# VectorE's score sums of graph k+1 moved in front of its statistics of graph k-1, in a two-layer graph kernel

**Profiler page.** How to read it: one execution, slowest core, us unless ns; L and a number is a source line. 1 busy time by engine, 2 the same in 40 slices (tenths; PEclk the granted TensorE clock), 3 DMA queues, 4 the chain that set the end, 5 groups by cost and what they waited for, 6 DMA issues and landing times.

```text
span 449.2 us, 8081 instructions
## 1 busy us (share of the span) xinstructions
PE 406.2 (90%) x2542; PEld 361.6 (80%) x2542; DVE 349.7 (78%) x949; ACT 244.3 (54%) x519; POOL 275.0 (61%) x462
## 2 busy tenths in 40 slices
PE   6899999999999999999999999999999999999751
PEld 5788888888889888888888888889888888888641
DVE  2667888888889888888888888788888888787742
ACT  3446566655555666555556655554666555556330
POOL 1154567666666676666667766666676666666543
PEclk9899999999999999999999999999999999999987
DMA  8835434434342444344334433343344322310001
GB/s 221 151 62 89 84 82 88 91 83 88 70 86 64 88 95 88 81 77 84 74 79 86 95 83 83 72 92 68 78 94 88 82 57 56 72 47 26 23 23 47
DMA packets 150329, 35.91 MB, mean 80 GB/s; under 512 B 132240, under 2 KB 149776, under 8 KB 150288
## 3 DMA queue, kind: packets, MB, share of 16 engines
q1 hardware_dynamic: 149040, 34.23, 35.9%
q10 hardware_dynamic: 1248, 1.18, 0.9%
HBM read 27.00 MB, written 8.39 MB: 79 GB/s over the span
## 4 chain that ended last, share of the span: by engine, by line
PE 53%; DVE 16%; ACT 10%; issue 10%; DVEq 4%; POOL 2%; POOLq 2%; DMA 1%; SPq 1%
PE go_ps L668 20%; PE vh_ps L668 19%; PE e_ps L668 10%; DVE g_lo L427 5%; ACT xwx L347 5%; DVE bn L458 4%; DVEq L459 4%; ACT g_hi L290 4%; DVE mv L461 3%; PE ta_ps L676 3%; PE u_ps L700 2%; DMA adjs<-in_adj 1%; POOLq L223 1%; SPq L161 1%; POOL res L259 1%
## 5 line engine op out<-in xcount | busy, mean ns | idle before, releaser
L219 POOL TENSOR_TENSOR ln_shift<-mv,minus_one 128x2 f32<-128x2 f32 x64 | 12.5, 196 | 92.1 <-DVE mv L461 91.9
L290 ACT ACTIVATE u_hi<-u_ps 128x512 fp32r<-128x512 f32 x32 | 19.2, 600 | 81.8 <-DVE scores L560 81.8
L427 DVE TENSOR_TENSOR g_lo<-go_ps,g_hi 128x256 fp32r<-128x256 f32 x64 | 27.1, 424 | 40.9 <-ACT g_hi L290 40.2
L215 POOL TENSOR_TENSOR v_lo<-v,v_hi 128x512 fp32r<-128x512 f32 x32 | 41.4, 1294 | 27.5 <-ACT v_hi L290 27.5
L215 POOL TENSOR_TENSOR et_lo<-et,et_hi 128x512 fp32r<-128x512 f32 x32 | 41.4, 1293 | 18.9 <-ACT et_hi L290 18.9
L347 ACT ACTIVATE xwx<-go_ps 128x256 f32<-128x256 f32 x64 | 24.5, 382 | 50.1 <-PE go_ps L668 50.1
L222 POOL TENSOR_TENSOR ln_rstd<-ln_var,minus_half 128x2 f32<-128x2 f32 x64 | 44.3, 692 | 9.4 <-issue 0.4
L668 PE MATMUL go_ps<-g_lo,at_hi 128*128 128x258 f32 x128 | 28.3, 302 | 23.0 <-DVE g_lo L427 23.0
L458 DVE BATCH_NORM_STATS2 bn<-y 128x6 f32<-128x256 f32 x128 | 47.0, 410 | 0.2 <-issue 0.2
L668 PE MATMUL vh_ps<-w_lo,xt_hi 128*128 128x512 f32 x128 | 42.9, 417 | 0.2 <-DVE v L581 0.2
L668 PEld LDWEIGHTS go_ps<-g_lo,at_hi 128*128 128x128 f32 x128 | 19.4, 188 | 29.3 <-issue 29.3
(11 more groups left out here) (97 smaller groups left out, 1199.4 us busy)
## 6 DMA issues: line engine op xcount, KB each, us to landing
x<-in_x SPq DMA_DIRECT2D x32, 256.0 KB, 3.0
adjs<-in_adj SPq DMA_DIRECT2D x128, 64.0 KB, 2.5
result<-res SPq DMA_DIRECT2D x32, 256.0 KB, 2.1
xs<-in_x SPq DMA_DIRECT2D x120, 64.0 KB, 2.5
wk<-in_L_gnn_Wk ACTq DMA_DIRECT2D x2, 256.0 KB, 7.1
wcat<-in_L_gnn_W SPq DMA_DIRECT2D x1, 512.0 KB, 5.2
bk<-in_L_gnn_bk SPq DMA_DIRECT2D x1, 384.0 KB, 6.7
wv<-in_L_gnn_Wv ACTq DMA_DIRECT2D x1, 256.0 KB, 3.7
```

What stands on the lines that cost most here:

```text
L215: nc.gpsimd.tensor_tensor(dst, src, hi.bitcast(f32), ALU.subtract).then_inc(finished, 1)
L290: nc.scalar.activation(dst, src, ACT.Copy).then_inc(finished, 1)
L427: nc.vector.tensor_tensor(dst, src, hi.bitcast(f32), ALU.subtract).then_inc(finished, 1)
```

**Starting point.**

- time, median of 3 runs: 451.76 us (449.08 to 452.48)
- profiled execution, its own time: 450.99 us
- profiled execution, span: 449.2 us
- granted TensorE clock, mean: 0.987 of full speed
- TensorE (PE) busy: 406.2 us, 90%
- VectorE (DVE) busy: 349.7 us, 78%
- GpSimd (POOL) busy: 275.0 us, 61%
- ScalarE (ACT) busy: 244.3 us, 54%

**Computes.**

```python
def _L0_gnn_ref(X, A, Wv, bv, aw, ab, Wk, bk):
    Xw = X @ Wv + bv
    sj = Xw @ aw[:d, 0]
    si = Xw @ aw[d:, 0]
    e = leaky_relu(sj[:, None, :] + si[:, :, None] + ab[0], negative_slope=0.2)
    alpha_matrix = A * exp(e)
    transition = alpha_matrix / (sum(alpha_matrix, axis=-1, keepdims=True) + 1e-12)
    for k in range(3):
        H = H + Xk @ Wk[k] + bk[k]
        Xk = einsum('bij,bjd->bid', transition, Xk)
    return relu(H)

def _L1_gnn_ref(x, adj, W):
    agg = einsum('bij,bjf->bif', adj, x) / maximum(sum(adj, axis=-1, keepdims=True), 1e-6)
    return relu(einsum('bnf,of->bno', concatenate([x, agg], axis=2), W))

x = layernorm(x + _L0_gnn_ref(x, adj, ...))
x = layernorm(x + _L1_gnn_ref(x, adj, W))
```

**Change tried.** In each steady iteration of VectorE's program `score_sums(k + 1)` (one small addition that reads `u_ps` after the product u is done, and whose result releases ScalarE's u_hi) stands in front of the two statistics instead of behind them. The other engines' programs are unchanged.

```diff
@@ -594,9 +594,9 @@
                 transpose_x(k + 3)
                 first_sum(k - 1)
                 low_g(k - 2, 0)
+                score_sums(k + 1)
                 first_statistics(k - 1)
                 second_statistics(k - 3)
-                score_sums(k + 1)
                 low_g(k - 2, 1)
                 low_u(k + 1)
                 row_inverse(k)
```

**Estimate beforehand.** TensorE, busy 90% of the span, was taken as the bound; 0.55 to 0.65 us for each of 31 pauses gave 17 to 20 us, and 451.8 less 18 gave 434.0 us, between 429 and 443.

**Effect.** The edit saved 5.0% of the run time.

| | before | changed |
|---|---|---|
| time, median | 452.12 us, 4 runs (449.08 to 453.21) | 428.99 us, 4 runs (426.95 to 430.77) |
| profiled execution, its own time | 450.99 us | 428.02 us |
| profiled execution, span | 449.2 us | 426.2 us |
| granted TensorE clock, mean | 0.987 | 0.985 |
| TensorE busy | 406.2 us, 90% | 401.8 us, 94% |

The ratio is 0.9497, with a 95% interval of 0.9431 to 0.9564: the change made the kernel 23.1 us faster.

A forecast was written before the change was run, and what follows sets the result against it.

The forecast's parts named there:

- The cause: VectorE's statistics delay the score sums, so ScalarE's u_hi and go copies run late; TensorE idles 23.0 us before the adjacency product.
- The size: Whole kernel: 17 to 20 of the 23.0 us idle before the adjacency product come back, 451.8 less 18 gives 434.
- that gain of one pause: TensorE before the adjacency product: 0.55 to 0.65 us back for each of 31 pauses; a shorter pause gives only itself.
- A remainder: TensorE before the adjacency product: g_lo from about 224.1 to 224.5, TensorE resumes near 224.65, about 0.2 us idle left.
- three pauses too many: TensorE before the adjacency product: all 31 pauses, 23.0 us in all, were counted as ones the change shortens.
- The new wait of VectorE: VectorE waits for u until about 221.65, spends 0.13 on the sums; the statistics move back by about 0.5 us.
- A small step: First statistics' result reaches GpSimd about 0.5 us later; ScalarE uses it only behind other copies.
- The way to a slower kernel: VectorE's wait for u makes its order the pace: 0.5 us in each of 29 iterations, about 466 us; slower: chance 0.02.

**Why the prediction was right on the cause and short on the size.**

- **The cause was right, and is shown.** The forecast was that score sums made late by VectorE's statistics held up ScalarE's u_hi (the high part of the product u), behind which its copies of the second half of go (the second layer's product) stood, and that TensorE paused for the g_lo that followed (the low part of go, which VectorE makes from those copies). The pause went from 23.0 us (31 times) to 4.1 us (3 times). With VectorE's order left as before and only ScalarE's u_hi moved behind those copies, the kernel took 429.01 us (the kernel before took 450.66 beside it), the same as the change's 428.99. So the main cause of the 23.1 us is that on ScalarE, which works in program order, an operation that waited for a late input stood in front of one whose input was ready. That the scores became ready earlier is worth nothing by itself: in that kernel they were as late as before.
- **The size was off, by 5 us.** 434 us was forecast, with a lower bound of 429; the median came at 428.99, on that bound and not inside it with room. The gain was forecast as 18 us, by 0.55 to 0.65 us for each of 31 pauses, and measured as 23.1 us. The term that failed is that gain of one pause. From the first to the last of the score transposes the changed kernel is 22.6 us shorter (391.6 to 369.0), which is 0.81 us in each of 28 steady iterations. Three things are in it:
  - *A remainder that wasn't there.* After the change, TensorE was to stay idle about 0.2 us an iteration, since VectorE's own order would end last. That was worked out from one iteration, in which the two statistics took 2.31 us (221.26 to 223.57; the forecast put the end near 223.45) and TensorE stood idle 0.94 us. Only one more of the 28 is like it; in the other 26 of the kernel before the statistics took 2.03 us and the idle time was 0.64 to 0.66 us. In the changed kernel the statistics take 2.02 us in 26 iterations (223.21 to 225.23 in one) and end with ScalarE's g_hi (225.19), so nothing of the pause is left. In the two where they take 2.35 and 2.38 us VectorE does end last, and TensorE still loses 0.2 us, of which 0.08 and 0.09 us are shown as idle. So the forecast's remainder is right for these two alone.
  - *Time lost in a pause that the idle row does not show.* Matmuls follow each other here every 0.12 us while each is shown as about 0.28 us long, so in a pause the last one still counts as busy for a while. In the usual iteration of the kernel before, 0.93 us passed between the last matmul's start and the next one's, where the changed kernel has 0.14 us: 0.79 us lost, 0.65 shown. The hidden part is 0.14 us a pause. From the first to the last of the score transposes the changed kernel is 22.6 us shorter, of which 18.6 us was idle time and 4.0 us busy time, with the same matmuls; 28 times 0.14 us is 3.9 us. With one VectorE addition put into the changed kernel in front of g_lo, the same stretch grew by 6.6 us, of which 2.8 us was idle time and 3.8 us busy time. The Trainium skill, Perfetto Trace Analysis, "Tensor Engine Instruction (MATMUL, LD_WEIGHTS)", states that the profiler estimates a matmul's end from its size and a delay of SBUF and does not observe it; the same page, "Identifying the Most-Contended Engine", says that TensorE's matmul busy share is not a good measure of how close a kernel is to its limit, because matmuls are pipelined. The traces here agree that this busy time misleads: from the first to the last of the score transposes it fell from 371.5 to 367.5 us for the same work.
  - *Against these, three pauses too many.* 31 were counted, but three of them, 0.69, 2.15 and 1.30 us, lie in the last iterations, where no graph k+1 is left whose scores could be late. They stand unchanged, and are the 4.1 us that are left.
- **The new wait of VectorE was priced rightly, and costs next to nothing.** It was forecast to delay the statistics by some 0.5 us; it is 0.32 us, plus 0.16 us for the sums. With the sums between the two statistics, where VectorE doesn't wait, the kernel took 427.65 us: within the noise of the change.
- **A small step missed.** The first statistics' result, which reaches GpSimd later, was to be used by ScalarE only behind other copies. ScalarE now does wait for GpSimd's work on it, 8.0 us in 30 waits where it was 2.3 us in 2. TensorE does not wait for it, so the time does not show it.
- **The way to a slower kernel, VectorE's order as the pace, did not come, but is near.** One added VectorE operation in front of the second g_lo takes 0.31 us of VectorE's time. It delays g_lo by 0.23 us and TensorE by 0.22 us in each steady iteration, and the kernel took 435.12 us, 6.1 us more: only about 0.09 us is spare.

What bounds the changed kernel is TensorE: in the steady state the chain that ended last is TensorE alone, with 12.12 us an iteration.

**What to carry to other kernels.**

When an engine idles in front of an operation, look at what stands behind it in the same program: here the work that mattered (the copies of go) showed no long wait of its own, because ScalarE's 2.5 to 2.8 us of idle time in each iteration were put down to u_hi in front of it. Either making the blocker's input early or moving the blocker back then gives the whole gain, and the trace of the other engine says how early is enough. To price a pause of TensorE, take the distance from the start of the last matmul to that of the next, less the usual distance, and not the idle time alone, and count only the pauses that the change can reach. Before you work out a gain from one iteration, check that it is a usual one: here the one that was read had a pause of 0.94 us, where 26 of 28 had 0.65 us.

**What the runs showed of the hardware.**

- A TensorE pause cost about 0.14 us more than its idle row showed, for matmuls of 258 columns at a granted clock of 1.00, which start 0.12 us apart and are shown as 0.28 us long: pauses of 0.79 us were shown as 0.65, and pauses of 0.22 us as 0.08. With the sums between the statistics one pause of 0.12 us was shown as none.
- Two VectorE operations in a row that don't depend on each other overlap in the records: the spare addition was shown as 0.39 us long, and the next operation started 0.31 us after it did.
- Pauses of 0.65 us shown as idle, about one in 12.9 us, did not lower the granted clock of TensorE: it was 1.00 from the first to the last of the score transposes both with them and without. All of the gain is waiting time.
